# Eight slots of wT for the ten chunks of a slab in a five-pass matrix iteration

### Which function is being tuned?

```python
def step(fy, _):
    r = flat_x - fy @ W_exp.T
    e = jnp.sqrt(jnp.sum(r * r))
    grad = -(r / e) @ W_exp
    return (fy - LR * grad, e)
# flat_x: _gn(x) flattened; fy starts as relu(conv3x3(_gn(x), Wff)), padded to 18x18
flat_y, energies = jax.lax.scan(step, flat_y, None, length=5)
opt = flat_y.reshape(B, C_OUT, HP, HP)[:, :, P:-P, P:-P]
return x + opt + conv1x1(_gn(x), Wbyp)
```

### Which lines change?

`wT` shrinks from 81 to 65 blocks of 192 columns. Chunks 8 and 9 are turned into the slots of chunks 0 and 1, of nine and eight blocks. The waits follow: chunk 8 waits until chunk 0 of its own slab is used, chunk 9 for chunk 1, chunk 0 for chunk 8 of the slab before, chunk 1 for chunk 9 of the slab before. The gradient between passes goes through the slots of chunks 6 and 7 instead of those of 8 and 9, so chunk 6 of the next head is turned behind it. The padded first `f` gets a tensor of its own, and at the start chunks 8 and 9 of the head are turned behind `fT`.

```diff
@@ -47,6 +47,9 @@
 PIECE_OF = [0, 0, 1, 1, 2, 2, 3, 3, 4, 5]
 CHUNK_AT = [0, 8, 16, 24, 32, 40, 48, 56, 64, 73, BLOCKS]
 
+SLOT_AT = [0, 9, 17, 25, 33, 41, 49, 57, 0, 9]
+WT_BLOCKS = 65
+
 FILL = [12, 12, 12, 12]
 START_FILL = [80, 16, 32]
 
@@ -80,7 +83,8 @@
         rest = [slabs[:, i * REST:(i + 1) * REST] for i in range(BUFS)]
         first_piece = [slabs[:, BUFS * REST + i * FIRST:BUFS * REST + (i + 1) * FIRST] for i in range(BUFS)]
         fT = sb("fT", [P, BLOCKS * B])
-        wT = sb("wT", [P, BLOCKS * ROWS])
+        wT = sb("wT", [P, WT_BLOCKS * ROWS])
+        f0_pad = sb("f0_pad", [P, QUAD_IMAGES * IMG]).rearrange("p (e s) -> p e s", s=IMG)
         x_rows = sb("x_rows", [P, BUFS, ROWS])
         y_sb = sb("y_sb", [P, ROWS])
         sT = sb("sT", [P, XS * 2 * B])
@@ -106,14 +110,13 @@
 
         x_raw = first_piece[0][:, 0:QUAD_IMAGES * HW]
         EARLY = 6
-        xn_pad = wT[:, CHUNK_AT[EARLY] * ROWS:][:, 0:QUAD_IMAGES * IMG].rearrange("p (e s) -> p e s", s=IMG)
-        f0_pad = wT[:, CHUNK_AT[EARLY + 2] * ROWS:][:, 0:QUAD_IMAGES * IMG].rearrange("p (e s) -> p e s", s=IMG)
+        xn_pad = wT[:, SLOT_AT[EARLY] * ROWS:][:, 0:QUAD_IMAGES * IMG].rearrange("p (e s) -> p e s", s=IMG)
         assert QUAD_IMAGES * IMG <= (CHUNK_AT[EARLY + 2] - CHUNK_AT[EARLY]) * ROWS
         w_conv = squares[:, 0:(TAPS + 1) * C].rearrange("p (t c) -> p t c", c=C)
-        ident = wT[:, BLOCKS * ROWS - P:]
-
-
-        room, at = wT[:, CHUNK_AT[8] * ROWS:], 0
+        ident = wT[:, WT_BLOCKS * ROWS - P:]
+
+
+        room, at = wT[:, SLOT_AT[6] * ROWS:], 0
         gT = room[:, 0:QUADS * BANK]
         gT_last = room[:, QUADS * BANK:QUADS * BANK + 2 * HALVES[0]]
 
@@ -202,7 +205,7 @@
             return rest[b][:, XS * (STARTS[n] - BANK):XS * (STARTS[n] + WIDTHS[n] - BANK)]
 
         def chunk_of_wT(n, xs):
-            return wT[:, CHUNK_AT[n] * ROWS:CHUNK_AT[n] * ROWS + (CHUNK_AT[n + 1] - CHUNK_AT[n]) * xs * Q]
+            return wT[:, SLOT_AT[n] * ROWS:SLOT_AT[n] * ROWS + (CHUNK_AT[n + 1] - CHUNK_AT[n]) * xs * Q]
 
         @block.sync
         def _(sp):
@@ -421,7 +424,8 @@
                     dve.wait_ge(landed[b][piece], loads * 16)
                 if not free:
 
-                    dve.wait_ge(t_used, S * CHUNKS + (n + 1 - CHUNKS))
+
+                    dve.wait_ge(t_used, S * CHUNKS + (n - 7 if n >= 8 else n - 1 if n < 2 else n + 1 - CHUNKS))
                 at, blocks = CHUNK_AT[n] - STARTS[piece] // Q, CHUNK_AT[n + 1] - CHUNK_AT[n]
                 to = chunk_of_wT(n, xs).rearrange("p (i x d) -> p x i d", x=xs, d=Q)
                 of = piece_of(p, b, piece, xs).rearrange("p (x i a) -> p x i a", x=xs, a=Q)[:, :, at:at + blocks]
@@ -450,12 +454,12 @@
             for h in range(2):
                 nc.vector.memset(g_bank[4 + h][:, HALVES[1]:HALVES[0]], 0.0).then_inc(g_zeroed, 1)
             dve.wait_ge(f0_stored, 16 * 2 * QUADS)
-            for n in range(EARLY + 2, CHUNKS):
-                turn(0, 0, n, 0, 1, HEAD_XS, free=True)
             dve.wait_ge(f0_loaded[0], 16 * QUADS)
             nc.vector.transpose(fT[:, 0:2 * BANK], f0_rows[:, 0:2 * BANK]).then_inc(f_ready, 2)
             dve.wait_ge(f0_loaded[1], 16 * QUADS)
             nc.vector.transpose(fT[:, 2 * BANK:], f0_rows[:, 2 * BANK:]).then_inc(f_ready, 4)
+            for n in range(EARLY + 2, CHUNKS):
+                turn(0, 0, n, 0, 1, HEAD_XS)
 
             def turn_s(S, b, xs=XS):
 
@@ -482,7 +486,7 @@
                 turn_after(0, 1)
                 dve.wait_ge(squared, last + 1)
                 nc.vector.tensor_reduce(e_col[:, 0:1], energy[:, :], AXIS_X, ALU.add).then_inc(e_sum, 1)
-                turn_after(2, 3, 4, 5, 6)
+                turn_after(2, 3, 4, 5)
                 dve.wait_ge(main_done, last + 1)
                 for q in range(QUADS):
                     nc.vector.transpose(gT[:, q * BANK:(q + 1) * BANK], g_bank[q][:, :]).then_inc(g_turned, 1)
@@ -508,8 +512,9 @@
                 step_f(2)
                 step_f(3)
 
+                turn_after(6)
+                step_f(4)
                 turn_after(7, 8)
-                step_f(4)
                 step_f(5)
                 turn_after(9)
```

### What did one profiled run look like?

How to read it: one execution, slowest core, us unless ns; L and a number is a source line. 1 busy time by engine, 2 the same in 40 slices (tenths; PEclk the granted TensorE clock), 3 DMA queues, 4 the chain that set the end, 5 groups by cost and what they waited for, 6 DMA issues and landing times.

```text
span 4148.7 us, 190196 instructions
## 1 busy us (share of the span) xinstructions
PE 3955.5 (95%) x88180; PEld 2540.2 (61%) x88180; DVE 3809.8 (92%) x2486; ACT 210.6 (5%) x661; POOL 7.3 (0%) x13
## 2 busy tenths in 40 slices
PE   6999999999999999999999999999999999999998
PEld 4666666656666666566666665666666566666665
DVE  6999999999999999999999999999999899999997
ACT  0000000000000000000000000000000000000000
POOL 0000000000000000000000000000000000000000
PEclk9999999999999999999999999999999999999999
DMA  8999999999999999999999999999999999999997
GB/s 325 418 423 423 422 423 422 423 388 420 423 422 423 422 423 422 385 423 423 423 423 423 422 414 392 423 423 423 422 423 422 408 397 423 423 422 423 422 423 295
DMA packets 201550, 1713.55 MB, mean 413 GB/s; under 512 B 24720, under 2 KB 35824, under 8 KB 91120
## 3 DMA queue, kind: packets, MB, share of 16 engines
q1 hardware_dynamic: 189664, 1704.96, 98.7%
q10 hardware_dynamic: 11792, 7.13, 0.6%
HBM read 1707.52 MB, written 4.47 MB: 413 GB/s over the span
## 4 chain that ended last, share of the span: by engine, by line
PE 45%; DMA 42%; DVE 10%; issue 2%; SPq 0%; DVEq 0%; ACT 0%; ACTq 0%
DMA slab<-w_pieces 41%; PE bank L610 33%; DVE wT L428 9%; PE bank L587 9%; PE bank L622 2%; PE bank L598 1%; PE bank L558 0%; DVE fT L499 0%; SPq L211 0%; DVEq L424 0%; ACT y_sb L360 0%; DMA slab<-f_scratch 0%; DMA slab<-x 0%; PE bank L662 0%; DVE wT L506 0%
## 5 line engine op out<-in xcount | busy, mean ns | idle before, releaser
L428 DVE STREAM_TRANSPOSE wT<-slab 128x1536 f32<-128x1536 f32 (+2 forms) x2150 | 3669.9, 1755 | 248.8 <-DMA slab<-w_pieces 245.2
L587 PE MATMUL bank<-wT,fT 128*32 128x192 f32 (+1 forms) x34830 | 1617.7, 327 | 110.3 <-DVE wT L428 95.1
L587 PEld LDWEIGHTS bank<-wT,fT 128*32 128x32 f32 x34830 | 1124.5, 110 | 601.0 <-DVE wT L428 226.7
L610 PE MATMUL bank<-slab,sT 32*32 32x512 f32 x40960 | 1416.5, 597 | 13.6 <-issue 10.2
L610 PEld LDWEIGHTS bank<-slab,sT 32*32 32x32 f32 x40960 | 757.0, 103 | 543.8 <-issue 274.4
L622 PE MATMUL bank<-slab,sT 64*64 64x256 f32 (+1 forms) x10240 | 668.9, 394 | 1.8 <-issue 1.8
L622 PEld LDWEIGHTS bank<-slab,sT 64*64 64x64 f32 x10240 | 460.2, 133 | 277.0 <-issue 178.7
L360 ACT ACTIVATE y_sb<-bank 128x192 f32<-128x192 f32 (+1 forms) x215 | 70.9, 330 | 3463.5 <-PE bank L587 3463.5
L598 PE MATMUL bank<-y_sb,fold_to 128*128 128x192 f32 (+1 forms) x860 | 196.3, 351 | 26.5 <-ACT y_sb L360 1.1
L598 PEld LDWEIGHTS bank<-y_sb,fold_to 128*128 128x128 f32 x860 | 133.3, 189 | 106.8 <-ACT y_sb L360 106.8
L464 DVE STREAM_TRANSPOSE sT<-bank 128x384 f32<-128x384 f32 (+1 forms) x215 | 117.2, 545 | 37.5 <-PE bank L598 37.2
(11 more groups left out here) (49 smaller groups left out, 60.9 us busy)
## 6 DMA issues: line engine op xcount, KB each, us to landing
slab<-w_pieces SPq DMA_DIRECT2D x840, 1536.0 KB, 12.7
slab<-w_left SPq DMA_DIRECT2D x210, 864.0 KB, 19.5
slab<-w_right SPq DMA_DIRECT2D x210, 768.0 KB, 20.9
slab<-head_pieces SPq DMA_DIRECT2D x20, 1024.0 KB, 10.2
x_rows<-xn_scratch ACTq DMA_DIRECT2D x210, 24.0 KB, 5.4
slab<-head_left SPq DMA_DIRECT2D x5, 576.0 KB, 13.3
slab<-head_right SPq DMA_DIRECT2D x5, 512.0 KB, 14.0
f_scratch<-wT SPq DMA_DIRECT2D x8, 162.0 KB, 5.0
```

Of the source, the lines that this page charges most:

```text
L428: nc.vector.transpose(to, of).then_inc(t_ready, 1)
L587: done = nc.tensor.matmul(y[k * B:(k + 1) * B], fT[:, block * B:(block + 1) * B], turned[:, i * rows:(i + 1) * rows], start=(0 < block < Q ...
L610: last = nc.tensor.matmul(g_bank[q][n * B:(n + 1) * B, :], sT[rows, at:at + B], piece_of(p, b, n, xs)[rows, x * BANK:(x + 1) * BANK], star ...
```

### How long did it take before?

| | before |
|---|---|
| median of 3 runs | 4151.89 us |
| the profiled execution's own time | 4150.45 us |
| its span | 4148.7 us |
| TensorE matmul busy | 3955.5 us (95%) |
| VectorE busy | 3809.8 us (92%) |
| ScalarE busy | 210.6 us (5%) |
| HBM over the span | 1707.52 MB read, 413 GB/s mean |
| chain that ended last | PE 45%, DMA 42%, DVE 10% |
| turning chunks (L428) | 2150 times, 3669.9 us |
| product 1 (L587) | 1617.7 us busy |
| product 2 (L610, L622) | 1416.5 us and 668.9 us busy |

### Did it help?

The kernel needs nearly the same time, 0.17% more.

The changed kernel takes 4159.77 us, the median of 22 runs (4153.6 to 4165.73); the kernel before, timed beside it, 4152.53 us (22 runs, 4147.85 to 4157.15). The ratio is 1.0017, interval [1.0011, 1.0023]: slower by 7.2 us, with 4.6 to 9.6 us inside the interval.

A forecast was written before the change was run, and what follows sets the result against it. The prediction took slab transfers, full at 423 GB/s, to bound the steady loop and expected nothing there; 4151.9 + 4.0 (between passes) + 0.2 (start) = 4156.1 us, predicted as 4156 us, range 4150 to 4163.

The forecast's parts named there:

- The length of the turn: Between passes: chunk 6's turn, now behind the gradient, makes the head's end about 1.15 us later, met four times.
- The time given back by the earlier gradient: Between passes: the gradient's transposes start earlier, giving back at most 0.3 us; the sum takes 0.15 us per boundary.
- Not absorbed by the transfers: Behind a boundary: transfers, already short of work at 252 GB/s, don't absorb the later head: 4 x (1.15 - 0.15) = +4.0 us.
- The waits for the shared slots: Steady loop: chunk 0's turn needs the previous slab's chunk 8 used, about 0.7 us to spare; nothing per slab.
- The strongest way to a slower end: Steady loop: chunk 0's turn delayed past its 0.7 us, 0.1 us in each of 210 slabs, 4173 us; slower: chance 0.12.
- The start: At the start: two turns moved behind f0 fall into 2.54 us in which DVE sat idle: +0.2 us.

### Why was the prediction right, and where its sum was too small?

The prediction was 4156 us, 4150 to 4163, with 0.84 on a change within 0.2%. The time, 4159.77 us, lies inside, and the direction of the sum was right; at 1.0017 with an interval to 1.0023 the change may also be just over 0.2%. The shift was forecast as +4.2 us and measured as +7.2 us, with an interval from 4.6 us: the sum was too small.

**The main cause is the order between passes.** The gradient took the slot of chunk 6, so that VectorE (DVE) turns this chunk of the next head slab behind the gradient and no longer ahead of it. Ahead, the turn ran while TensorE (PE) was still in product 2; behind, it stands on the chain to the head's last chunk. With that turn put back ahead (the gradient going through the first `f`'s own tensor) and all else of the change kept, the kernel took 4151.72 us against 4152.01 us, ratio 1.0000 [0.9991, 1.0009]. With that order alone on the kernel before it took 4155.67 us, +3.7 us with 0.0 to 7.5 us inside the interval, and with three turns moved 4166.18 us, +14.2 us with 9.1 to 19.1 us inside it.

**The length of the turn: right.** It was put at 1.15 us, from five turns in 5.74 us, at each of four boundaries. The distance from PE's first move of the gradient to ScalarE's copy of the head's sum grew from 9.85 to 10.99 us at the first boundary, and by 1.13 us at the third. The four together grew by 5.1 us in the profile of the changed kernel, by 4.6 us in a second profile of it and by 4.3 us with the order alone, where four turns of 1.13 us are 4.5 us. The Trainium skill ("Vector Engine (DVE) Microarchitecture Reference", section "The reshape front-end and per-opcode configuration") says that the transpose is pipelined to one element per cycle and lane. The trace agrees that the time goes with the columns: 1.15 us for 1024 and 1.74 us for 1536 are both about 1.13 ns a column.

**The time given back by the earlier gradient: mis-sized.** The prediction let the gradient's earlier transposes give back 0.15 us a boundary on average, since PE had stood idle 0.64 us ahead of its first move and the profile put that down to them. The profile of the changed kernel shows nothing given back. At the first boundary its transposes ended 1.4 us ahead of PE's first move, and PE stood idle the same 0.64 us behind its last product; from the last slab's copy to that move it was 12.65 us before and 12.61 us after. At the other three boundaries PE's first move followed its last product without a gap in the kernel before too, so there was no wait to shorten. Without this credit the sum is 4 x 1.13 + 0.2 = 4.7 us, just inside the measured interval. In the kernels with the new order on the old slots the idle time at the first boundary was 0.36 to 0.48 us, so some 0.2 to 0.3 us may come back there once; that is at most half of the 0.6 us that was credited.

**Not absorbed by the transfers: right.** The prediction said that the transfers, short of work behind a boundary, would not take up the delay. With three turns moved, 13.6 us if each costs its length, the time came out at +14.2 us, though with 9.1 to 19.1 us inside the interval. The profiles are sharper: from the head's copy to that of the last slab the four passes behind a boundary took 3174.2 us in sum before, 3173.8 us in the changed kernel and 3173.9 us with three turns moved. What is lost at a boundary isn't won back behind it.

**The waits for the shared slots: right.** The turn of chunk 0 now needs the previous slab's chunk 8 used, and the prediction gave it about 0.7 us to spare. The new waits alone gave 0.9998 [0.9989, 1.0007], though DVE then waited 28.2 us for product 1 instead of 3.2 us; all of these waits stand in the first six slabs of a pass. The strongest way to a slower end, 0.1 us lost in each of 210 slabs, didn't happen: the last 31 slabs of a pass took 586.7 to 587.4 us before and 586.6 to 587.5 us after.

**The start: too small to see.** For the two turns of the first head that moved behind the first `f` the forecast was +0.2 us. The kernel with the new start and the old order took no longer than before within 3.7 us, and the copy for the first head came at 59.0 us before and at 58.8 and 60.1 us in the two profiles of the changed kernel.

**What stays open.** Between 4.7 us and the two measurements of the changed kernel (+7.2 and +7.1 us by medians) are about 2.5 us, which the intervals, from 4.6 and from 2.1 us, do not set apart from nothing. Order and waits together, on the old slots, gave +5.7 us. In its two profiled executions the changed kernel's PE reached its first move of the gradient on average 0.5 us later after the last slab's copy than before, 13.80 and 13.67 us against 13.19 us. That stretch has pauses inside product 2 for which the profile shows no wait. At the third boundary the pause comes behind the 137th matmul of that product and at the fourth behind the 151st in every one of the eight profiles, those of the old order too, with 0.5 to 1.6 us of idle time; the longest, 1.56 us, is in the kernel with the turn put back, which was no slower. So the pauses are not made by the change, and whether it lengthens them can't be said with one or two profiles of each kernel.

### What carries over to other kernels?

When a buffer is shared to save memory, the wait it adds in the loop may be free while the order it forces somewhere else is not: here eight slots for ten chunks cost nothing that could be measured (1.0000 [0.9991, 1.0009]), and one 1.13 us turn moved behind a gradient cost about its full length at each of four boundaries. Ask of every piece of work that changes place what ran beside it there: it was covered by another engine's product and now stands on the chain. If the memory is there, giving the displaced user another tensor whose life is over (here that of the first f) keeps both the slots and the order.

### What did the runs show of the hardware that was not expected?

PE pauses inside product 2 at the boundaries, with no wait in the profile: in the kernel before, at the fourth boundary, two matmuls of L610 start 1.82 us apart, and in the changed kernel, at the third, 2.14 us, where most start some tens of ns apart. The place is fixed: at the third boundary it is behind the 137th matmul of the product and at the fourth behind the 151st, in all eight profiled executions of seven kernels. The length isn't: the idle time is 0.74 to 1.56 us at the third and 0.50 to 1.50 us at the fourth. What PE waits for there, no run shows.

The fastest and the slowest of 28 runs of one kernel lie 10 us apart (4146.89 to 4157.53 us), wider than the whole effect of the change, so only medians over many runs tell such changes apart. Whether the pauses make this spread isn't shown.
